# The exp instructions of a key tile grouped as two pairs of banks instead of one bank and three, in a float32 cross-attention

## What was changed

Only the way in which the exps of a tile are split over its four banks is changed.

```diff
 def exps_of(t):
     first = entry(t, 0) % BANKS
-    if first in (0, 1, 2, 3, 6):
-        return (0, 1), (1, 4)
-    return ((0, 1), (1, 3), (3, 4)) if first == 4 else ((0, 1), (1, 2), (2, 4))
+    if first == 4:
+        return (0, 2), (2, 3), (3, 4)
+    return ((0, 1), (1, 3), (3, 4)) if first == 6 else ((0, 2), (2, 4))
```

## The program it belongs to

```python
q = (query @ Wq + bq).reshape(B, Sq, 16, 8).transpose(0, 2, 1, 3)     # Sq = 100
k = (key @ Wk + bk).reshape(B, Sk, 16, 8).transpose(0, 2, 1, 3)       # Sk = 1444
v = (value @ Wv + bv).reshape(B, Sk, 16, 8).transpose(0, 2, 1, 3)
scores = jnp.einsum('bhqd,bhkd->bhqk', q, k) / np.sqrt(8)
attn = jax.nn.softmax(scores, axis=-1)
out = jnp.einsum('bhqk,bhkd->bhqd', attn, v)
return out.transpose(0, 2, 1, 3).reshape(B, Sq, 128) @ Wo + bo
```

## Where the time went without the edit

| | before |
|---|---|
| device time, median of 3 | 1223.46 us (1222.36 to 1223.59) |
| time of the profiled execution | 1223.19 us |
| span of its profile | 1221.3 us |
| TensorE matmuls busy (PE) | 1122.6 us, 92% |
| TensorE weight loads busy (PEld) | 576.8 us, 47% |
| ScalarE busy (ACT) | 875.2 us, 72% |
| VectorE busy (DVE) | 593.2 us, 49% |
| chain that ended last | PE 82%, DVE 8%, DMA 6%, ACT 2% |
| of it, scores (PE L557) and value products (PE L571) | 29% and 25% |
| exps (ACT L876), first and last start | 354.5 and 1028.8 us |

### Profiler output for the unedited kernel

How to read it: one execution, slowest core, us unless ns; L and a number is a source line. 1 busy time by engine, 2 the same in 40 slices (tenths; PEclk the granted TensorE clock), 3 DMA queues, 4 the chain that set the end, 5 groups by cost and what they waited for, 6 DMA issues and landing times.

```text
span 1221.3 us, 31188 instructions
## 1 busy us (share of the span) xinstructions
PE 1122.6 (92%) x11511; PEld 576.8 (47%) x11511; DVE 593.2 (49%) x1861; ACT 875.2 (72%) x1354; POOL 85.1 (7%) x131
## 2 busy tenths in 40 slices
PE   8548888886879999999999999999999997899997
PEld 3335555553743444444444444444444443677775
DVE  6999887876741313122131313122131311688886
ACT  4435555553258989898999989898989987465654
POOL 1114333330000000000000000000000000000000
PEclk9779999998989999999999999999999999899999
DMA  4039999997021213122221213121221210000000
GB/s 127 1 136 332 362 351 374 368 363 300 1 53 59 105 53 106 53 90 70 77 82 59 100 53 106 53 94 65 77 82 63 97 53 2 2 8 14 7 14 14
DMA packets 33031, 135.21 MB, mean 111 GB/s; under 512 B 4464, under 2 KB 11612, under 8 KB 32988
## 3 DMA queue, kind: packets, MB, share of 16 engines
q1 hardware_dynamic: 32988, 134.71, 31.4%
HBM read 81.09 MB, written 53.61 MB: 110 GB/s over the span
## 4 chain that ended last, share of the span: by engine, by line
PE 82%; DVE 8%; DMA 6%; ACT 2%; issue 1%; SPq 0%; DVEq 0%; ACTq 0%
PE ps L557 29%; PE ps L571 25%; DMA arena<-ctxT_dram 6%; PE ps L473 5%; PE ps L708 5%; PE ps L479 4%; PE ps L696 4%; PE ps L701 4%; PE ps L553 1%; DVE arena L1007 1%; PE ps L526 1%; PE ps L689 1%; PE ps L539 1%; DVE arena L1035 1%; PE ps L525 1%
## 5 line engine op out<-in xcount | busy, mean ns | idle before, releaser
L876 ACT ACTIVATE arena<-ps 128x400 f32<-128x400 f32 (+4 forms) x864 | 610.1, 761 | 70.0 <-PE ps L557 41.1
L557 PE MATMUL ps<-arena 32*128 32x400 f32 (+1 forms) x3072 | 383.1, 545 | 4.9 <-DVE arena L1282 4.9
L571 PE MATMUL ps<-arena 128*18 128x200 f32 x6144 | 335.8, 336 | 0.2 <-ACT arena L876 0.2
L571 PEld LDWEIGHTS ps<-arena 128*18 128x18 f32 x6144 | 142.1, 97 | 261.6 <-issue 114.5
L1286 DVE COPY arena<-ps 128x400 f32<-128x400 f32 x32 | 18.4, 574 | 381.2 <-PE ps L571 381.2
L557 PEld LDWEIGHTS ps<-arena 32*128 32x128 f32 (+1 forms) x3072 | 127.1, 177 | 135.0 <-ACT arena L876 102.5
L473 PE MATMUL ps<-wv_s,arena 128*128 128x128 f32 (+1 forms) x768 | 102.2, 288 | 42.2 <-DMA arena<-ctxT_dram 14.9
L473 PEld LDWEIGHTS ps<-wv_s,arena 128*128 128x128 f32 (+1 forms) x768 | 89.9, 192 | 69.7 <-ACT arena L796 43.5
L789 ACT ACTIVATE arena<-ps 128x512 f32<-128x512 f32 (+1 forms) x96 | 48.5, 565 | 76.0 <-DMA v_d<-arena 68.8
L479 PE MATMUL ps<-arena,wk_s 128*128 128x482 f32 (+1 forms) x192 | 87.9, 594 | 0.0
L963 POOL TENSOR_TENSOR arena<-arena 128x256 f32<-128x256 f32 x100 | 72.8, 728 | 174.9 <-DVE arena L1147 174.1
(11 more groups left out here) (156 smaller groups left out, 879.0 us busy)
## 6 DMA issues: line engine op xcount, KB each, us to landing
v_d<-arena SPq DMA_DIRECT2D x32, 864.0 KB, 8.8
arena<-v_d SPq DMA_DIRECT2D x32, 864.0 KB, 4.5
arena<-ctxT_dram SPq DMA_DIRECT2D x34, 722.0 KB, 6.9
k_d<-arena SPq DMA_DIRECT2D x32, 722.0 KB, 9.5
arena<-k_d SPq DMA_DIRECT2D x32, 722.0 KB, 4.1
out_dram<-arena SPq DMA_DIRECT2D x8, 200.0 KB
arena<-w_dram SPq DMA_DIRECT2D x3, 512.0 KB
arena<-xT_dram SPq DMA_DIRECT2D x2, 512.0 KB, 4.5
```

What stands on the lines that cost most here:

```text
L557: return nc.tensor.matmul(ps[0:m, bank, 0:4 * T], kT[u][lo:lo + 32, t * 128:t * 128 + m], qbd[u][lo:lo + 32, :, :], start=True, stop=True)
L571: last = nc.tensor.matmul(ps[32 * j:32 * j + 2 * VW, ACC, un * 200:un * 200 + 200], vst[u][0:m, t, c:c + 2 * VW], pexp[t % 3][0:m, o:o + 200],
L876: nc.scalar.activation(pexp[t % 3][0:m, 4 * T * lo:4 * T * hi].rearrange("p (a n) -> p a n", a=hi - lo), ps[0:m, bank:bank + hi - lo, 0:4 ...
```

## A guess before measuring

The prediction took TensorE to set the pace in the attention stage. From 1223.5 us it took off 15.2 us gained at tile 7 and added 3 us given back: 1211 us, range 1206 to 1220 us.

## Timing with the edit

Run time went up by 1.1%.

| | before | after |
|---|---|---|
| device time, median | 1223.53 us (1222.36 to 1224.79) | 1236.97 us (1236.26 to 1239.98) |
| ratio to before, 95% interval | | 1.0114 (1.0094 to 1.0134) |
| span of the profile | 1221.3 us | 1234.3 us |
| a batch, from one output projection to the next, mean of the trace without the first | 21.13 us | 21.57 us |

What follows compares the result with a forecast made beforehand.

Steps and rivals of the forecast that it cites:

- What bounds the stage: Attention stage: TensorE sets the pace; ScalarE gains nothing, two pairs costing 1678 ns against 1670 ns.
- The gain: Tile 7's last score group: pairs free bank 1 of tile 6 earlier, ending a 0.49 us stall; 15.2 us.
- The loss: Ordinary tiles: last score group's bank freed 0.34 us later, first exp waits for two groups; 0.1 us a batch, 3 us.
- trouble behind the tiles of three exps: Behind a tile of three exps little slack is left; counted within the 3 us given back in all.
- The way to the other side: Later release stalls the last score group, 0.06 us in 11 tiles and 32 batches: 21 us, 1229 us; slower 0.08.

## Afterwards

### Why the prediction was wrong

**The main cause.** The changed kernel is slower because in ordinary tiles the first exp now reads two banks and takes 0.84 us in place of 0.50. The fourth score group of the next tile needs the first of these banks. It is released 1.91 us after the tile's scores began, but the next tile's scores begin after 1.69 us. TensorE, which sets the pace, waits 0.20 us in five tiles of every twelve. That is 0.98 us a batch, against 0.49 us gained at tile 7 and 0.04 at tile 0: batches 0.45 us longer, and a time of 1236.97 us in place of 1223.53. That the late bank is the cause is shown by making it later still: with three banks in the first exp of eight tiles the longest stalls grew to 0.50 to 0.57 us, and the kernel took 1302.71 us.

**What bounds the stage: right.** The prediction said that TensorE sets the pace and that ScalarE gains nothing, and it looked for gain and loss only where TensorE waits for a bank. In the attention stage the chain stayed on TensorE's scores and value products, before and after; and with three banks in the first exp and one in the second, ScalarE had three instructions fewer in a batch and the kernel was 80 us slower.

**The gain: right, in place and in size.** The prediction said that the exp of three banks in tile 6 holds back tile 7's last score group by 0.49 us in 31 batches, 15.2 us, and that pairs would end this. With pairs in tile 6 alone the kernel took 1208.02 us in place of 1222.99, 15.0 us less.

**The loss: this is the step that failed.** The prediction put the later release of the first bank at "0.1 us a batch, 3 us in all", because "the slack there looks just about enough". It had seen the right wait and the right 0.34 us. What it had not done was to lay the slack beside it: from block start to first exp 0.97 us, one bank 0.50, release 0.05, together 1.52 us of 1.69, so 0.17 us of slack against 0.33 us of extra length and 0.04 us of later start. That leaves 0.20 us of stall. All three durations stood in the timeline of the kernel before. The four score groups start together, too: in the trace, in an unstalled block all eight weight loads start and end within 0.31 us, so the fourth group is no late one with time to spare. The loss measured 29 us in place of 3. From pairs in tile 6 alone to the whole change the time goes from 1208.02 to 1236.97 us, and the trace's batch from 20.65 to 21.57 us, which is 0.92 us in place of 0.1.

Of the trace, the part from the first output projection (386.2 us before, 386.4 after) to the last (1034.2 and 1047.9 us) is 13.5 us longer, and the time is 13.4 us longer. From the first score matmul to the last it is 16.6 us (675.6 and 692.2), but 3 of these are no stall of this kind: in the kernel after, the first scores began 2.9 us earlier and stood still in the first tiles of the first batch.

The prediction also looked for trouble behind the tiles of three exps. Of those, two begin with one bank and the tiles behind them did not stall (0.88 and 0.81 us, the length without a stall); the one that begins with two banks stalled its successor like any other pair. The number of exps was not what mattered.

**Why every second tile.** A stall of 0.20 us moves the next block back by just as much, to 1.89 us after the stalled one, while the stalled tile's own first exp still starts 1.01 us after its block and frees its bank at about 1.91 us, so the next tile has no stall. That is why only five of twelve tiles stall. With pairs everywhere but in tile 6 the long stall at tile 7 kept tile 8 free and four short stalls were left, so gain and loss do not simply add: the kernel took 1248.65 us, where their sum would give 1252.

**The way to the other side: right in kind.** The prediction named exactly this release as the strongest way to slower, with 1229 us from 0.06 us in each of 11 tiles. The time was 1236.97 us, from 0.20 us in 5 tiles. Its chance of 0.08 was too small for a term whose size rested on a look and not on a subtraction.

**The later start alone does little.** With the splits of before and only the wait for a second score group added, the kernel took 1225.58 us against 1222.99. The start moved by 0.04 us, which the slack holds everywhere but at tile 7.

The Trainium skill, page "Perfetto Trace Analysis", section "Optimizing Scalar/DVE Operations", says that where ScalarE isn't saturated but makes bubbles on another engine, breaking its instructions up may complete work sooner. The runs agree where a longer instruction was shortened, and add a condition: the cut must free the bank that is wanted next. In tile 6, one bank and three made into two pairs gained 15 us; in the other tiles the same regrouping lengthened the first exp, which frees the bank that is wanted next, and lost 29.

### What to carry to other kernels

Where a ring of buffers ties two engines, read for each consumer instruction which entry the producer wants next, and subtract: start to start of the producer's blocks, minus block start to the moment at which the entry is released. Here that was 1.69 - 1.52 = 0.17 us, and a change that made the freeing instruction 0.33 us longer had to stall. Choose the split tile by tile, from the entry that is wanted next at that place: one bank first in eleven tiles and a pair first in tile 6 took 1208 us, where one bank first in all tiles took 1223 us and a pair first wherever the banks allowed it 1237 us (in ten of the twelve).

### What was not expected of the hardware

- Four score matmuls on different groups of 32 rows start together; when the last of the four came 0.20 us late, the next instructions on TensorE came 0.20 us late too, and the profile shows no idle time for it: TensorE was "busy" for 676.99 of 677 us while it did 2.2% less work. A wait inside a block of overlapping matmuls is seen in the block's length (1.08 against 0.88 us) or in the stretch of its weight loads (0.51 against 0.31 us).
- Exps of one, two and three banks took 504, 839 and 1166 ns, so each further bank adds about 330 ns and each instruction about 172 ns on top. Their records overlap: in the timeline of the kernel before, the four exps from 629.21 us took 2.92 us, less than the 3.01 us that their durations (1164, 504, 831 and 511 ns) add up to. Behind a first exp of one bank, which lasts 0.50 us, the second starts after 0.40 us.
